# Two transformer layers on one core: score rounds that run on across the seam, projections in another PSUM bank, another order of stages

**Profile.** How to read it: one execution, slowest core, us unless ns; L and a number is a source line. 1 busy time by engine, 2 the same in 40 slices (tenths; PEclk the granted TensorE clock), 3 DMA queues, 4 the chain that set the end, 5 groups by cost and what they waited for, 6 DMA issues and landing times. The chain is left out here.

```text
span 1623.5 us, 42844 instructions
## 1 busy us (share of the span) xinstructions
PE 1421.7 (88%) x16864; PEld 1221.0 (75%) x16864; DVE 1176.4 (72%) x2407; ACT 928.6 (57%) x1754; POOL 734.4 (45%) x982
## 2 busy tenths in 40 slices
PE   5888999889899988989798888989889898898977
PEld 4767878778787877878687786868778687786866
DVE  5667676767767676776887878777787778777763
ACT  3355656557565655756466564655646466564644
POOL 3133424334342433435657465563745647456421
PEclk9989999999999999999998999999999999999997
DMA  6110101101010010101111000000000000000000
GB/s 219 49 46 10 43 19 29 41 13 57 10 40 22 29 41 13 57 9 44 35 47 60 15 20 16 15 27 8 21 15 15 28 12 18 18 11 15 2 14 14
DMA packets 34245, 49.27 MB, mean 30 GB/s; under 512 B 3489, under 2 KB 24929, under 8 KB 34049
## 3 DMA queue, kind: packets, MB, share of 16 engines
q1 hardware_dynamic: 33760, 46.01, 9.0%
q10 hardware_dynamic: 288, 0.52, 0.1%
HBM read 38.08 MB, written 8.45 MB: 29 GB/s over the span
## 5 line engine op out<-in xcount | busy, mean ns | idle before, releaser
L1065 DVE TENSOR_REDUCE neg_max<-score 128x8 f32<-128x1024 f32 x224 | 272.8, 1218 | 86.2 <-PE score L645 77.0
L645 PE MATMUL score<-k_t,q_t 32*128 32x256 f32 x1792 | 253.8, 400 | 46.2 <-DVE neg_max L1065 18.0
L666 PE MATMUL score_t<-q_less,k_t 32*128 32x128 f32 x3584 | 267.7, 289 | 26.7 <-DVE q_less L1075 25.4
L943 ACT ACTIVATE probs_t<-score_t 128x1024 f32<-128x1024 f32 x168 | 172.1, 1024 | 164.1 <-PE score_t L666 116.1
L666 PEld LDWEIGHTS score_t<-q_less,k_t 32*128 32x128 f32 x3584 | 224.5, 191 | 37.9 <-DVE q_less L1075 29.0
L645 PEld LDWEIGHTS score<-k_t,q_t 32*128 32x128 f32 x1792 | 164.2, 187 | 87.1 <-DVE neg_max L1065 45.4
L858 ACT ACTIVATE xt<-p_mix,mod_now 128x128 f32<-128x128 f32 x384 | 154.4, 455 | 123.8 <-PE p_mix L570 104.8
L1122 DVE TENSOR_TENSOR hid_lo<-hid,hid_hi 128x256 fp32r<-128x256 f32 x256 | 129.9, 518 | 103.7 <-ACT hid L928 101.6
L1282 POOL TENSOR_TENSOR xt_lo<-xt,xt_hi 128x256 fp32r<-128x256 f32 x128 | 96.1, 751 | 199.8 <-ACT xt_hi L863 199.0
L713 PE MATMUL p_unit<-w_out,heads_t 128*128 128x256 f32 x512 | 153.8, 426 | 19.6 <-ACT q_t L902 8.2
L543 PE MATMUL p_out<-w_hi,hid_lo 128*128 128x256 f32 x512 | 149.5, 292 | 0.9 <-DVE hid_lo L1122 0.3
(11 more groups left out here) (154 smaller groups left out, 4076.5 us busy)
## 6 DMA issues: line engine op xcount, KB each, us to landing
ctxt<-in_ctxT SPq DMA_DIRECT2D x16, 512.0 KB, 3.7
side<-gates SPq DMA_DIRECT2D x15, 512.0 KB, 4.5
x_new<-in_x SPq DMA_DIRECT2D x32, 128.0 KB, 2.0
x_mid<-xs SPq DMA_DIRECT2D x8, 512.0 KB, 3.4
x_new<-x_mid SPq DMA_DIRECT2D x32, 128.0 KB, 2.0
out<-xs SPq DMA_DIRECT2D x8, 512.0 KB, 3.0
k_t<-in_L_f_wT SPq DMA_DIRECT2D x2, 1024.0 KB, 5.4
probs_t<-in_L_xcond_fc_w SPq DMA_DIRECT2D x1, 1024.0 KB, 8.5
```

The source lines that it names most:

```text
L645: mm = pe.matmul(score_banks(b, h)[:, r % 2, t * 2 * N:(t + 1) * 2 * N].rearrange("p (e n) -> p e n", e=2), q_t[s][rows(r), t, tokens], k_ ...
L666: mm = pe.matmul(turned_banks(b, h)[:, r % 2, x * N:(x + 1) * N], k_t[s][rows(r), t, e, tokens], q_less[rows(r), j % 2, t, e, :], start=Tr ...
L943: op = act.activation(dst, src, ACT.Exp)
L1065: dve.tensor_reduce(by_half[:, 2 * h:2 * h + 2, 0:CT, :], score_banks(b, h)[:].rearrange("p r (t e n) -> p r t e n", t=CT, e=2), AX.X, ALU ...
```

**Old kernel.**

- median of 3 runs: 1623.37 us (1621.5 to 1623.74)
- the profiled execution, its own time: 1625.34 us
- its span: 1623.5 us
- mean granted TensorE clock: 0.961 of full speed
- VectorE busy: 1176.4 us (72%)
- ScalarE busy: 928.6 us (57%)
- GpSimd busy: 734.4 us (45%)

**Reference program.**

```python
# layer 0 (layer 1: the same stages with its own weights, rope on q and k, no gates)
xm1 = _ln(x) * (1 + scale_sa) + shift_sa
qkv = (xm1 @ qkv_w + qkv_b).reshape(Bx, Nx, 3, H, HD)
attn = softmax(einsum('bnhd,bmhd->bhnm', q, k) * SCALE)
sa = einsum('bhnm,bmhd->bnhd', attn, v).reshape(Bx, Nx, C) @ sa_proj_w + sa_proj_b
x = x + gate_sa * sa
qc = (_ln(x) @ q_w + q_b);  kvc = context @ kv_w + kv_b
attn_c = softmax(where(context_mask, -inf, einsum('bnhd,bshd->bhns', qc, kc) * SCALE))
x = x + einsum('bhns,bshd->bnhd', attn_c, vc).reshape(Bx, Nx, C) @ ca_proj_w + ca_proj_b
xm3 = _ln(x) * (1 + scale_ff) + shift_ff
x = x + gate_ff * (gelu(xm3 @ fc1_w + fc1_b) @ fc2_w + fc2_b)
```

**Change tried.** The product counts and the mathematics stay. What changes:

- `score_at` and `turned_score_at` depend on the group. Before, both attentions put their first two score halves into step 1 (of their own count) and their last two turned halves into one step, each pair in the two bank pairs. After, self attention of every group but the first starts at step 0 with one half a step, while the cross attention of the group before ends with one half a step; the last turned half of cross attention and the first score half of the next self attention share a round. The pairs stay where self attention ends and cross attention begins.
- Projections go to the bank `p_max`, which the transposed maxima use; `p_unit` is left to the units. Waits for a free bank are computed for this bank as well.
- The MLP's products are put on the steps with other counts.
- The order of stages within a step changes on TensorE (norm before maxima), ScalarE, VectorE and GpSimd; one unit of layer 1 moves from step 2 to step 1, and the copies of the modulation by one step.

```diff
-EARLY_STATS = -16
+EARLY_STATS = -18
-MOD_AT = (-13, -6, 19)
+MOD_AT = (-12, -5, 20)
-              (-6, -5, -3, 2, 3, 4, 6, 7, 12, 14, 16, 17))
+UNIT_STEPS = ((-6, -5, -3, 2, 3, 4, 6, 7, 11, 14, 16, 18), (-6, -5, -3, 1, 3, 4, 6, 7, 12, 14, 16, 17))
...
-MLP_COUNTS = ((2, 1, 2, 8, 2, 7, 7, 1, 0, 2), (2, 5, 2, 5, 7, 2, 5, 2, 1, 1))
+MLP_COUNTS = ((3, 1, 7, 2, 8, 2, 5, 3, 0, 1), (3, 1, 7, 2, 8, 2, 5, 3, 0, 1))
...
+def opens(group, s):
+    return s == CROSS or group == 0
+def closes(group, s):
+    return s == SELF or group == GROUPS - 1
-def score_at(step):
+def score_at(group, step):
-            if step == start + max(2 * b + h, 1):
+            if step == start + max(2 * b + h, int(opens(group, s))):
-def turned_score_at(step):
+def turned_score_at(group, step):
-            if step == start + AT_EXP + min(2 * b + h, 2 * GB - 2):
+            if step == start + AT_EXP + min(2 * b + h, 2 * GB - 1 - int(closes(group, s))):
...
-PE_ORDER = ("round", "proj", "max", "norm", "mlp", "first", "unit", "mix")
+PE_ORDER = ('round', 'proj', 'norm', 'max', 'mlp', 'first', 'unit', 'mix')
+HOME = {'mix': 'mix', 'norm': 'mix', 'max': 'max', 'proj': 'max', 'unit': 'unit'}
...
-        def score_banks(b, h):
-            return score_t if b == 0 and h == 1 else score
-        def turned_banks(b, h):
-            return score if b == GB - 1 and h == 1 else score_t
+        def score_banks(group, s, b, h):
+            return score_t if opens(group, s) and b == 0 and h == 1 else score
+        def turned_banks(group, s, b, h):
+            return score if closes(group, s) and b == GB - 1 and h == 1 else score_t
...
             def scores(group, s, b, h):
-                elif b == 0:
+                elif b == 0 and opens(group, s):
                     pe.wait_ge(exps_made, group * 16 + 2 * j)
                 else:
-                    pe.wait_ge(max_made, group * 16 + 2 * j + h - (1 if b == 1 and h == 0 else 0))
+                    pe.wait_ge(max_made, group * 16 + 2 * j + h - int(opens(group, s) and b == 1 and h == 0))
...
             def turn_max(group, j):
                 pe.wait_ge(max_made, group * 16 + 2 * j + 2)
-                if group or j:
-                    pe.wait_ge(queries_less[1], group * 8 + j)
+                bank_free(group, "max", j)
...
             def project(group, s, b):
-                bank_free(group, around(group, *UNIT_BANK), "proj", j)
+                bank_free(group, "proj", j)
                 for t in range(CT):
-                    mm = pe.matmul(p_unit[:, 0:D], heads_t[:, t, :], w_out[:, s, t, :], start=(t == 0), stop=(t == CT - 1))
+                    mm = pe.matmul(p_proj[:, 0:D], heads_t[:, t, :], w_out[:, s, t, :], start=(t == 0), stop=(t == CT - 1))
...
# ScalarE, order in a step before: split weights, context, gelu, low keys, exps, table priming, modulate, move unit
# ScalarE, order in a step after:  context, split weights, exps, low keys, gelu, modulate, table priming, move unit
# VectorE, before: ..., low weights, normalise, heads, blocks, moments, swap, ..., take output, copy mod, hidden
# VectorE, after:  low weights, normalise, ..., heads, blocks, swap, moments, ..., take output, hidden, copy mod
```

More of the change, by code:

```diff
@@ L54 @@
 START = (0, CROSS_FROM)
-AT_TURN_MAX, AT_EXP, AT_MIX, AT_BLOCKS, AT_HEADS, AT_PROJ, AT_STATS, AT_Z, AT_LNT = 2, 3, 6, 7, 8, 9, 10, 11, 11
-ACT_UNIT, ACT_MOD = 0, 0
-DVE_KEYS, DVE_SWAP, DVE_OUT = 1, 1, 0
+AT_TURN_MAX, AT_EXP, AT_MIX, AT_BLOCKS, AT_HEADS, AT_PROJ, AT_STATS, AT_Z, AT_LNT = (2, 3, 6, 7, 8, 9, 10, 11, 11)
+ACT_UNIT, ACT_MOD = (0, 0)
+DVE_KEYS, DVE_SWAP, DVE_OUT = (1, 1, 0)
 POOL_ROTATE = 1
 KEYS_LAG = 3
-FIRST_STATS, FIRST_Z, FIRST_LNT = -12, -11, -10
-EARLY_STATS = -16
+FIRST_STATS, FIRST_Z, FIRST_LNT = (-12, -11, -10)
+EARLY_STATS = -18
 AT_CTX = -3
 AT_MASK = 7
-MOD_AT = (-13, -6, 19)
+MOD_AT = (-12, -5, 20)
 UNITS = [("k", SELF, 0), ("q", SELF, 0), ("k", SELF, 1), ("q", SELF, 1), ("v", SELF, 0), ("v", SELF, 1),
@@ L83, in mlp_order @@
     return [(kind, FT * half + f) for kind, f in u]
-MLP_FROM = PERIOD + 10
-MLP_COUNTS = ((2, 1, 2, 8, 2, 7, 7, 1, 0, 2), (2, 5, 2, 5, 7, 2, 5, 2, 1, 1))
+MLP_FROM = 36
+MLP_COUNTS = ((3, 1, 7, 2, 8, 2, 5, 3, 0, 1), (3, 1, 7, 2, 8, 2, 5, 3, 0, 1))
 MLP_AT, GELU_AT, OUT_AT, HIDDEN_AT = [[{} for _ in range(LAYERS)] for _ in range(4)]
@@ L155, in normed_at @@
         yield 0, b
-PE_ORDER = ("round", "proj", "max", "norm", "mlp", "first", "unit", "mix")
+PE_ORDER = ('round', 'proj', 'norm', 'max', 'mlp', 'first', 'unit', 'mix')
 PLACE = {stage: n for n, stage in enumerate(PE_ORDER)}
 BATCHES = [(s, b, START[s] + 2 * b) for s in range(2) for b in range(GB)]
[L164 to L168, removed]
+HOME = {'mix': 'mix', 'norm': 'mix', 'max': 'max', 'proj': 'max', 'unit': 'unit'}
+USES = [[(at + AT_MIX, PLACE["mix"], "mix", 4 * s + b) for s, b, at in BATCHES]
+        + [(at + AT_TURN_MAX, PLACE["max"], "max", 4 * s + b) for s, b, at in BATCHES]
+        + [(at + AT_LNT, PLACE["norm"], "norm", 4 * (s + 1) + b) for s, b, at in BATCHES]
+        + [(FIRST_LNT + b, PLACE["first"], "norm", b) for b in range(GB)]
+        + [(at + AT_PROJ, PLACE["proj"], "proj", 4 * s + b) for s, b, at in BATCHES]
+        + [(step, PLACE["unit"], "unit", n) for n, step in enumerate(steps)] for steps in UNIT_STEPS]
+BANK_USES = {home: [sorted(use for use in uses if HOME[use[2]] == home) for uses in USES] for home in ("mix", "max", "unit")}
 def use_before(banks, stage, n):
@@ L294, in build_blocks @@
         p_out = bank("p_out")
+        home = {"mix": p_mix, "max": p_max, "unit": p_unit}
+        p_norm, p_proj = home[HOME["norm"]], home[HOME["proj"]]
         mix_by_slot = p_mix[:].rearrange("p (c q e i) -> p c e q i", c=CT, q=N // 32, e=2)
         up_ring = [score_t[:, 0], score_t[:, 1], score[:, 0], score[:, 1]]
-        def score_banks(b, h):
-            return score_t if b == 0 and h == 1 else score
-        def turned_banks(b, h):
-            return score if b == GB - 1 and h == 1 else score_t
+        def score_banks(group, s, b, h):
+            return score_t if opens(group, s) and b == 0 and h == 1 else score
+        def turned_banks(group, s, b, h):
+            return score if closes(group, s) and b == GB - 1 and h == 1 else score_t
         p_mod = score[:, 0]
@@ L549, in w, with bank_free @@
                 return w_hi[:, c:c + width], w_lo[:, c:c + width]
-            def bank_free(group, banks, stage, n):
-                before = use_before(banks, stage, n)
+            def bank_free(group, stage, n):
+                before = use_before(around(group, *BANK_USES[HOME[stage]]), stage, n)
                 if before is None:
@@ L560, in bank_free @@
                     pe.wait_ge(ln_moved[m // GB], (group + d) * 4 + m % GB + 1)
+                elif stage == "max":
+                    pe.wait_ge(queries_less[1], (group + d) * 8 + m + 1)
                 elif stage == "proj":
@@ L567, in turn_z @@
                 pe.wait_ge(z_made[k], group * 4 + b + 1)
-                bank_free(group, around(group, MIX_BANK), "norm", 4 * k + b)
+                bank_free(group, "norm", 4 * k + b)
                 for c in range(CT):
-                    mm = pe.transpose(p_mix[:, c * P:(c + 1) * P], z[:, z_slot(k, b), c * P:(c + 1) * P], ident[:])
+                    mm = pe.transpose(p_norm[:, c * P:(c + 1) * P], z[:, z_slot(k, b), c * P:(c + 1) * P], ident[:])
                 mm.then_inc(z_turned[k], 1)
@@ L598, in make_unit @@
                     hi, lo = xt_hi, xt_lo
-                bank_free(group, around(group, *UNIT_BANK), "unit", n)
+                bank_free(group, "unit", n)
                 col, stride, at = {("k", SELF): (W_QKV, 3 * D, D), ("q", SELF): (W_QKV, 3 * D, 0),
@@ L639, in scores @@
                         mask = mask_row[rows(r), tokens].unsqueeze(1).broadcast_to([32, SLOTS, N])
-                        pe.matmul(score_banks(b, h)[:, r % 2].rearrange("p (x n) -> p x n", x=SLOTS), ones_row[rows(r), :], mask,
+                        pe.matmul(score_banks(group, s, b, h)[:, r % 2].rearrange("p (x n) -> p x n", x=SLOTS), ones_row[rows(r), :], mask,
                                   start=True, stop=False, skip_group_check=True)
@@ L655, in turned_scores @@
                 pe.wait_ge(queries_less[0], group * 8 + j + 1)
-                if 0 < b + h and (b < GB - 1 or h == 0):
+                if not (opens(group, s) and b + h == 0) and not (closes(group, s) and b == GB - 1 and h == 1):
                     pe.wait_ge(exps_made, group * 16 + 2 * j + h)
@@ L665, in products @@
                     for r in (2 * h, 2 * h + 1):
-                        mm = pe.matmul(turned_banks(b, h)[:, r % 2, x * N:(x + 1) * N], k_t[s][rows(r), t, e, tokens],
+                        mm = pe.matmul(turned_banks(group, s, b, h)[:, r % 2, x * N:(x + 1) * N], k_t[s][rows(r), t, e, tokens],
                                        q_less[rows(r), j % 2, t, e, :], start=True, stop=True)
@@ L674, in score_round @@
```

(66 more changed lines are left out.)

7 lines of the change are left out of this document (2 added, 5 removed).

**Estimate beforehand.** The prediction took TensorE to bound the kernel, busy 1421.7 of 1623.5 us. From 1623 us it took 21 for the bank and 21 for the seam and added 15 for counts and stages: 1596 us, 1570 to 1620 in 8 of 10 cases.

**After the run.** Change in run time: -2.8%.

The changed kernel takes 1577.39 us (1576.11 to 1582.15) against 1623.55 us before: ratio 0.9724, 95% interval 0.9702 to 0.9745, 46 us faster. The forecast was 27 us faster.

What follows compares the result with a forecast made beforehand.

Steps and rivals of the forecast that it cites:

- TensorE is the bound and only its idle time can shrink: Whole kernel: TensorE is busy 1421.7 of 1623.5 us, no product is removed, only some 200 us of idle time can shrink.
- The bank is worth two thirds of its 31.2 us of waits, 21 us: Shared bank p_unit: projections and QKV units wait on each other 31.2 us; moving projections to the maxima's bank saves 21 us.
- The seam saves half of the 42.3 us waited for q_less, 21 us: Cross attention to next self attention: one half a step shortens turned rounds' 42.3 us waits for q_less; 21 us saved.
- The counts and the order of stages cost 15 us: MLP steps of up to eight products, others thin, and moved VectorE and ScalarE stages delay something else: 15 us charged.
- The rival, the transposed maxima held up by VectorE's taking of a projection: Maxima's bank: transposition waits for VectorE, delaying every q_less; 42.3 us grow by half, 31.2 us stay: 1644 us; slower 0.13.

**Why the prediction came out low, point by point.**

The forecast was 1596 us, 27 us faster; the kernel took 1577.4 us, 46 us faster, inside the range of 1570 to 1620 us. The direction was right, two of its terms were too large, and the term that it charged against the change had the wrong sign; these errors cancel in part, so it is partly luck that the time lies in the range. The main cause of the outcome is that TensorE waited less in layer 0: its seven measured groups took 626.7 us instead of 664.0 us, 37.3 us less, of which 27.3 us is idle time and 10.0 us busy time for the same products, at a granted clock of 1.00 instead of 0.98. The waits of projections and units on each other (12.3 us there) are gone, and the transposed norms wait 4.2 us instead of 15.4 us for VectorE's transposed blocks. Three parts made it in about equal shares, by runs that took one back each: the bank of the projections 12.1 us, the even rounds at the seam 12.3 us, the MLP's new counts 14.3 us.

**TensorE is the bound and only its idle time can shrink.** Right for the sum (busy 1421.7 us before, 1419.1 us after), but only because two opposite moves cancel: busy time fell by 10.0 us in layer 0 and rose by 7.9 us in layer 1, with the granted clock (0.98 to 1.00, and 0.96 to 0.95). The prediction took busy time as fixed, but it moves with the granted clock. The 10.0 us are not all won by that: one group of layer 0 ran at 1.00 in the kernel before too, with 85.2 us of busy time, and took 94.5 us, where the five like it took 94.8 to 95.2 us at 0.98 with 86.4 to 86.7 us. A part of what the clock gives back, TensorE then idles.

**The bank is worth two thirds of its 31.2 us of waits, 21 us.** The waits of projections and units on each other did go; what failed is the size of the term, which took most of a removed wait as time saved. With the bank changed alone in the old kernel the time fell by 13.0 us, and taking it back in the new one cost 13.4 us. Nearly all of that is in layer 0 (15.3 us alone; 12.1 us taken back). In layer 1 the change alone won nothing: its 13.5 us of bank waits turned into waits of the next score round on ScalarE's gelus (9.4 us, before 3.4) and on GpSimd's rotation of the queries (8.6 us, before none listed). In the whole execution with the bank alone, TensorE's idle time fell by only 4.6 us and its busy time by 12.1 us, so the larger part of the gain did not come as waiting saved. That split rests on one trace of each kernel, and executions of the kernel before differ by up to 8.5 us among themselves.

**The seam saves half of the 42.3 us waited for q_less, 21 us.** The step that failed is where this wait sits in the kernel before. Of it, 20.6 us are seven waits of 2.9 us, one in each measured group of layer 1, for the last sequence of cross attention, not for the first of self attention; after the change they are still 20.2 us. At the place that the prediction meant, the first turned round of the next self attention, the kernel before waited 0.33 us in three of those groups and not at all in the others, although two maxima do stand in line on VectorE there (1.16 and 1.21 us). This is that round in one group of the kernel before, and then in the changed kernel with the old rounds at the seam:

```profile
1099.28 0.48 PE L645 MATMUL score<-k_t,q_t 32*128 32x256 f32 x2 [0.33 <-DVE q_less L1075]
```

```profile
1064.84 0.48 PE L659 MATMUL score<-k_t,q_t 32*128 32x256 f32 x2 [2.70 <-DVE q_less L1088]
```

In the trace of the changed kernel VectorE, GpSimd and TensorE stand like this at one of the 2.9 us waits (each row start, us, what):

```profile
1037.67 3.77 DVE L1068 TENSOR_SCALAR k_t<-side,head_mask,one_row 128x256 f32<-128x256 f32 x2
...
1042.80 0.86 DVE L1088 SCALAR_TENSOR_TENSOR q_less<-p_max,head_mask,q_t 128x256 f32<-128x256 f32 x2
```

```profile
1038.88 2.42 POOL L1352 TENSOR_TENSOR ctx_lo<-ctxt,ctx_hi 128x1024 fp32r<-128x1024 f32 x1
```

```profile
1043.32 2.08 PE L680 MATMUL score_t<-q_less,k_t 32*128 32x128 f32 x16 [2.83 <-DVE q_less L1088]
```

q_less stands behind VectorE's copy of the high keys, and that copy ends 0.1 us after GpSimd's split of the context (1041.44 against 1041.30 us). So it is in three of the seven groups; in the other four it is the next instruction, the product of the head blocks, that takes 2.58 us instead of 0.41 us beside the split:

```profile
1139.92 2.58 DVE L1106 TENSOR_TENSOR head_blocks<-mix_blocks,rden 128x256 f32<-128x256 f32 x1
```

```profile
1139.80 2.41 POOL L1352 TENSOR_TENSOR ctx_lo<-ctxt,ctx_hi 128x1024 fp32r<-128x1024 f32 x1
```

The change leaves these on the same steps. In three of the seven groups the round behind the wait runs at half clock, 2.08 us against 1.16 us for the same sixteen products at full clock in three others.

The even rounds were worth 13.5 us all the same: that much the time rose with them taken back and the rest left as changed. In layer 0 they are worth 12.3 us, 9.1 us of it idle time: without them step 0 at the seam is empty, TensorE gathers several short waits there (0.32, 0.74 and 0.87 us at one seam of the kernel before), and its clock then falls to half. In layer 1 they do what was forecast, but to a wait that the other parts had first opened: with them taken back, the first turned round of self attention waits 2.33 to 2.70 us a group for q_less, and the waits for q_less are 66.0 us in all instead of 44.5 us. That these 21.5 us match the 21 us of the forecast is luck: 13.9 us of them stand in the changed kernel as waits for the negated maxima, and layer 1 gains 3.8 us. The bank alone did not open that wait (45.2 us of waits for q_less with it alone); which other part did was not tried.

**The counts and the order of stages cost 15 us.** Wrong in sign. Taking back the MLP's counts cost 10 us, the order of stages 18 us, and the step of one unit in layer 1, which the forecast did not count, 15 us. A step of eight products, which the forecast charged for, stood in the old counts of layer 0 as well. With the old counts put back, layer 0's norms waited 12.7 us for VectorE's transposed blocks instead of 4.2 us, while layer 1 was 4.5 us faster. In the changed order exponentials stand ahead of gelus on ScalarE; with the old one put back the opening score of cross attention waited 13.8 us for gelus (3.4 us in the kernel before). Which single swap of stages did it was not tried.

**The rival, the transposed maxima held up by VectorE's taking of a projection.** It did not come about. With the bank changed alone the maxima waited 4.9 us for projections in all (2.8 for xs and 2.1 for delta); the waits for q_less were 45.2 us instead of 42.3 us. In the changed kernel no such wait of the maxima is listed.

**Where the sum goes.** The five parts taken back one by one cost 69.4 us, half as much again as the 46 us that the change gave. In layer 0 they add up to 41.4 us against 37.3 us. The excess lies in layer 1: 26.6 us against 8.1 us. There idle time fell by 15.9 us with the whole change and 7.9 us of it went again at a lower clock. That the lower clock follows from the way the remaining gaps fall is read from the trace; no run moved a gap alone to show it.

**What to carry to other kernels.**

A sum of waits at a shared buffer is not what a second buffer brings (here 31.2 us of waits and 13.0 us of time): look at what the waiting engine would meet next, as it is that wait (here gelus and the rotation in layer 1) which takes the time over. Before a wait is put down to a seam, find its place in the timeline; the same pair of names can stand for another step, and here 2.9 us a group belonged to VectorE work that ran long beside a GpSimd split. A sum of waits that is the same before and after does not show that a part did nothing for it: take the part back and compare. Cut the trace at one point of each group and compare idle time, busy time and clock by stage: one set of counts won 14.3 us in one layer and lost 4.5 us in the other, which the total hides.

**What the hardware showed that was not expected.**

The same copy of keys by VectorE (128x256 f32, SBUF to SBUF) took 0.41 us in the median and 2.45 us at most in the changed kernel, here its instructions, min, median and max in ns:

```profile
L1068 DVE TENSOR_SCALAR k_t<-side,head_mask,one_row x64: 379/408/2449, 739.5 to 1494.0; 128x256 f32<-128x256 f32 x64
```

The long ones at the 2.9 us waits fall beside GpSimd's 2.42 us split of the context and end with it (1041.44 against 1041.30 us). The Trainium skill, page "SBUF — State Buffer", section "Who interferes with whom", says that VectorE's tensor_scalar, where it uses a second port, and GpSimd take one shared pair of ports in turn and that the later one stands still until the earlier is done. The two ends 0.1 us apart agree with it; moving the split was not tried.

Less idle time did not always mean more speed: with the old MLP counts layer 1 had 5.0 us more idle time and was still 4.5 us faster than in the changed kernel, at a granted clock of 0.97 instead of 0.95.
